# A recommendation tower on one core: the last table's one-hot pick for two tiles at a time, and one more tile whose rows SyncE fetches

## The diff under test

Table 26 is loaded in tile 0, between weight blocks 15 and 16 of the staging order (`TABLE_AFTER`), with five staging slots in place of four. It is then picked in every tile, so that no tile gathers it. The pick is made in the even tiles for two tiles at once: the one-hot is 125 x 8 x 256, made in two halves of the old size in steps 4 and 5, and the 16 matrix products have 256 columns and fill two places of the bank. ScalarE copies the second place apart (`copy_next`: the high part, and column 26 of the next tile's `emb`), VectorE makes its low part (`next_low`), and the odd tile's group 8 uses these.

SyncE fetches table 25's rows for tiles 4, 6, 9, 11 and 14; the row numbers are loaded once into SBUF and read into registers from there, 32 at a time. The loads of the context and of the one-hot's row numbers go from SyncE's queue to ScalarE's. The space for GpSimd's DMA descriptors goes from 4,096 to 2,048 bytes. Not shown in the diff are smaller widths: odd tiles copy two features of group 8 in place of three, `y` is 16 columns wide in place of 128 and is not cleared, and one column block less is turned for the pair products.

```diff
-    STAGES = 4
+    STAGES = 5
...
-    PICK_FROM = 2
+    TABLE_AFTER = 15
...
-    picked_t = ids_rows.rearrange("(t b) -> t b", b=P)
+    picked_t = ids_rows.rearrange("(t b) -> t b", b=2 * P)
...
-    FETCH_TILES = [5, 8, 11, 14]
-    FETCH_PARTS = [0, 48, 96, P]
+    FETCH_TILES = [4, 6, 9, 11, 14]
...
-    LOADED = 16
-    def picked_in(t):
-        return PICK_FROM <= t < LAST
-    def gathers_in(t, g):
-        return FEATS - (g == GROUPS - 1) * (picked_in(t) + (t in FETCH_TILES))
+    LOADED = 32
+    def picks_start(t):
+        return t % 2 == 0
+    def gathered_feats(t, g):
+        if g < GROUPS - 1:
+            return range(FEATS)
+        return [k for k in range(FEATS) if g * FEATS + k != PICKED
+                and not (g * FEATS + k == FETCHED and t in FETCH_TILES)]
...
-        STAGED = W1_CHUNKS + W2_PAIRS + TABLE_HALVES
+        STAGED = W1_CHUNKS[:TABLE_AFTER] + TABLE_HALVES + W1_CHUNKS[TABLE_AFTER:] + W2_PAIRS
+        EARLY = NF + len(TABLE_HALVES)
...
+        def staged_upto(f):
+            return f + len(TABLE_HALVES) * (f > TABLE_AFTER)
...
+        def next_bank_of(t):
+            return p_group[ORDER.index((t, GROUPS - 1)) % 2][:, FEATS, :]
+        def feats_in(t, g):
+            return FEATS if g < GROUPS - 1 or picks_start(t) else FEATS - 1
...
-                        fetch_ids[at:at + LOADED].unsqueeze(0), engines=[mybir.EngineType.SP], min_val=0, max_val=FETCH_ROWS - 1,
+                    fetch_ids_sb[t:t + 1, b:b + LOADED], engines=[mybir.EngineType.SP], min_val=0, max_val=FETCH_ROWS - 1,
...
+            sp.dma_start(fetch_ids_sb[:], fetch_ids.rearrange("(t b) -> t b", b=P)).then_inc(fetch_ids_loaded, 16)
...
+            sp.dma_start(pick_ids_first[:], picked_t[0].partition_broadcast(PICK_ROWS)).then_inc(pick_ids_loaded, 16)
...
-                load_ctx(t)
+                sp.dma_start(ctx_sb[:, t, :], ctx_t[:, t, :]).then_inc(ctx_loaded[t], 16)
...
-            sp.wait_ge(w_low_done, len(STAGED))
-            for t in range(PICK_FROM, TILES):
-                load_ctx(t)
-                if t < LAST:
-                    load_pick_ids(t)
-                if (t - 2) // 3 < len(FETCH_TILES):
-                    fetch_rows((t - 2) // 3, (t - 2) % 3)
+            sp.wait_ge(fetch_ids_loaded, 16)
+            for n in range(len(FETCH_TILES)):
+                for b in range(0, P, LOADED):
+                    fetch_rows(n, b)
...
                 for g in range(GROUPS):
...
-                    for k in range(gathers_in(t, g)):
+                    for k in gathered_feats(t, g):
...
+            def load_ctx(t):
+                act.wait_ge(ctx_used, t - 1)
+                act.dma_start(ctx_sb[:, t % 2, :], ctx_t[:, t, :]).then_inc(ctx_loaded[t % 2], 16)
+            def load_pick_ids(t):
+                act.wait_ge(w_low_done, len(STAGED))
+                act.wait_ge(pick_done, t)
+                act.dma_start(pick_ids[:], picked_t[t // 2].partition_broadcast(PICK_ROWS)).then_inc(pick_ids_loaded, 16)
+            def copy_next(t):
+                wait(act, group_used, t * GROUPS)
+                nc.scalar.activation(next_high[:], next_bank_of(t), ACT.Copy).then_inc(next_high_done, 1)
+                wait(act, round_done, t * ROUNDS)
+                nc.scalar.activation(emb[(t + 1) % 2][:, :, PICKED], next_bank_of(t), ACT.Copy).then_inc(next_copied, 1)
...
             def group_copies(t, g):
...
+                if g == GROUPS - 1 and picks_start(t):
+                    copy_next(t)
...
-                if t == 1 and n != "pairs" and NF + n < len(STAGED):
-                    weight_high(NF + n)
+                if t == 1 and n != "pairs" and EARLY + n < len(STAGED):
+                    weight_high(EARLY + n)
+                if n == 6 and 2 <= t + 1 < TILES:
+                    load_ctx(t + 1)
+                if n == 7 and t < LAST and picks_start(t + 1):
+                    load_pick_ids(t + 1)
...
             def group_low(t, g):
...
+                if g == GROUPS - 1 and picks_start(t):
+                    dve.wait_ge(next_high_done, t // 2 + 1)
+                    dve.wait_ge(next_copied, t // 2 + 1)
+                    nc.vector.tensor_tensor(next_low[:], next_bank_of(t), next_high[:].bitcast(F32),
+                                            ALU.subtract).then_inc(next_low_done, 1)
...
-            def make_pick(t):
-                dve.wait_ge(pick_ids_loaded[t % 2], ((t - PICK_FROM) // 2 + 1) * 16)
-                dve.wait_ge(w_low_done, len(STAGED))
-                wait(dve, pick_used, t - PICK_FROM)
+            def make_pick(t, half):
+                if half == 0:
+                    dve.wait_ge(pick_ids_loaded, (t // 2 + 1) * 16)
+                    wait(dve, pick_used, t // 2)
+                onehot, numbers = (pick, pick_ids) if t else (pick_first, pick_ids_first)
+                columns = slice(half * P, (half + 1) * P)
...
-                ids_b = pick_ids[t % 2][:].unsqueeze(1).broadcast_to([PICK_ROWS, PICK_CHUNKS, P])
-                nc.vector.tensor_tensor(pick[:], ids_b, rows, ALU.is_equal).then_inc(pick_done, 1)
+                ids_b = numbers[:, columns].unsqueeze(1).broadcast_to([PICK_ROWS, PICK_CHUNKS, P])
+                nc.vector.tensor_tensor(onehot[:, :, columns], ids_b, rows, ALU.is_equal).then_inc(pick_done, 1)
...
-                if n == 4 and PICK_FROM <= t < LAST:
-                    make_pick(t)
+                if n in (4, 5) and picks_start(t):
+                    make_pick(t, n - 4)
...
             def pick_rows(t, dst):
...
-                pe.wait_ge(pick_done, t - PICK_FROM + 1)
+                pe.wait_ge(pick_done, t + 2)
+                pe.wait_ge(w_low_done, TABLE_AFTER + len(TABLE_HALVES))
+                onehot = pick if t else pick_first
...
-                if g == GROUPS - 1 and picked_in(t):
-                    pick_rows(t, bank_of(t, g)[:, FEATS - 1, :])
+                if g == GROUPS - 1 and picks_start(t):
+                    pick_rows(t, p_group[ORDER.index((t, g)) % 2][:, FEATS - 1:FEATS + 1, :])
...
-                for k in range(gathers_in(t, g)):
+                for k in gathered_feats(t, g):
...
+                if g == GROUPS - 1 and not picks_start(t):
+                    pe.wait_ge(next_low_done, t // 2 + 1)
...
+                    if k < feats_in(t, g):
+                        high, low = emb_high[:, s % SPLIT, k, :], emb_low[:, s % SPLIT, k, :]
+                    else:
+                        high, low = next_high[:], next_low[:]
+                    last = three_passes(p_hid1[t % 2][:], high, low, w1_high[:, f, :], w1_low[:, f, :], f == 0, False)
...
-    nc = bacc.Bacc("TRN2", target_bir_lowering=False, num_devices=1, dynamic_dma_scratch_size=4096)
+    nc = bacc.Bacc("TRN2", target_bir_lowering=False, num_devices=1, dynamic_dma_scratch_size=2048)
```

More of the change, by code:

```diff
@@ L111, in later @@
                 return late.enter_context(nc.sbuf_tensor(name, shape, dt))
-            pick = later("pick", [PICK_ROWS, PICK_CHUNKS, P], F32R)
-            pick_ids = [later(f"pick_ids_{k}", [PICK_ROWS, P], I32) for k in range(2)]
+            pick = later("pick", [PICK_ROWS, PICK_CHUNKS, 2 * P], F32R)
+            pick_ids = later("pick_ids", [PICK_ROWS, 2 * P], I32)
             hid2 = later("hid2", [P, HID2], F32)
+        with nc.sbuf_tensor("y_rows", [TILES, P], F32) as y_rows:
+            pass
         stage_room = sb("stage_room", [P, STAGES, HID1])
@@ L156, in dlrm_tower @@
         ctx_loaded = [sem(f"ctx_loaded_{k}") for k in range(2)]
-        pick_ids_loaded = [sem(f"pick_ids_loaded_{k}") for k in range(2)]
+        pick_ids_loaded = sem("pick_ids_loaded")
+        next_high_done = sem("next_high_done")
+        next_copied = sem("next_copied")
+        next_low_done = sem("next_low_done")
+        fetch_ids_loaded = sem("fetch_ids_loaded")
         y_stored = sem("y_stored")
@@ L226, in diagonals @@
         def diagonals(first, rows):
-            return bass.AP(products, ROWS_Q + first * (ROWS_Q + 1),
+            return bass.AP(products, first * (ROWS_Q + 1),
                            [[WIDE * ROWS_Q, P], [ROWS_Q + 1, rows], [ROWS_Q, DELTAS]])
@@ L259, in load_weight, with fetch_rows @@
                 sp.dma_start(dst, src).then_inc(w_loaded[slot], 16)
[L261 to L265, removed]
+            def fetch_rows(n, b):
                 t = FETCH_TILES[n]
-                if part == 0 and n >= 2:
+                if b == 0 and n >= 2:
                     sp.wait_ge(group_transposed, FETCH_TILES[n - 2] * GROUPS + GROUPS)
-                for b in range(FETCH_PARTS[part], FETCH_PARTS[part + 1], LOADED):
-                    at = t * P + b
-                    _, rows = nc.values_load_multi_w_load_instructions(
-                        fetch_ids[at:at + LOADED].unsqueeze(0), engines=[mybir.EngineType.SP], min_val=0, max_val=FETCH_ROWS - 1,
-                        skip_runtime_bounds_check_because="ids are row numbers of the table")
-                    for k in range(LOADED):
```

(18 more changed lines are left out.)

51 lines of the change are left out of this document (28 added, 23 removed).

## The computation

```
e = stack([tbl_0[ids[:, 0]], ..., tbl_26[ids[:, 26]]], axis=1)          # 2048 x 27 x 128
pairs = einsum('bfd,bgd->bfg', e, e)[:, upper triangle without diagonal]  # 351 products
h = concat([e flat, pairs, dense_ctx])                                   # 3456 + 351 + 16
h = relu(h @ W_top1 + b_top1)      # 3823 -> 512
h = relu(h @ W_top2 + b_top2)      # 512 -> 256
y = h @ W_top3                     # 256 -> 1
```

## Where the time went without the edit

| | |
|---|---|
| time, three runs | 558.83 us median, 558.7 to 559.23 |
| the profiled execution | 559.26 us, span from first to last instruction 557.5 us |
| TensorE busy | 522.9 us, 94% of the span |
| GpSimd busy | 399.2 us, 72% |
| ScalarE, VectorE busy | 255.6 us and 243.9 us, 46% and 44% |
| DMA | 38.80 MB moved, mean 70 GB/s over the span |

### Its profile

How to read it: one execution, slowest core, us unless ns; L and a number is a source line. 1 busy time by engine, 2 the same in 40 slices (tenths; PEclk the granted TensorE clock), 3 DMA queues, 4 the chain that set the end, 5 groups by cost and what they waited for, 6 DMA issues and landing times.

```text
span 557.5 us, 12647 instructions
## 1 busy us (share of the span) xinstructions
PE 522.9 (94%) x4420; PEld 429.9 (77%) x4420; DVE 243.9 (44%) x491; ACT 255.6 (46%) x488; POOL 399.2 (72%) x419
## 2 busy tenths in 40 slices
PE   0769889999999999999999999999999999999996
PEld 0547668878788788888888888888888888888884
DVE  3563533436254352534435253443525344352544
ACT  3674545353353535435353543535354353533542
POOL 6777777777777777777777777777777777777600
PEclk9998999999999999999999999999999999999999
DMA  6784321212112112211212121221212122111100
GB/s 171 257 256 130 110 54 57 57 54 60 53 56 59 55 54 56 60 54 57 59 54 59 54 59 54 58 61 55 59 54 59 53 57 60 55 53 54 53 2 1
DMA packets 27041, 38.80 MB, mean 70 GB/s; under 512 B 12455, under 2 KB 16504, under 8 KB 26978
## 3 DMA queue, kind: packets, MB, share of 16 engines
q0 software_dynamic: 13280, 27.22, 17.6%
q1 hardware_dynamic: 13698, 10.77, 6.7%
HBM read 37.96 MB, written 0.01 MB: 68 GB/s over the span
## 4 chain that ended last, share of the span: by engine, by line
PE 72%; POOL 17%; issue 6%; DMA 3%; ACT 1%; DVE 0%; DVEq 0%; ACTq 0%; POOLq 0%
POOL gathered L320 17%; PE p_hid L668 17%; PE p_hid L670 16%; PE p_hid L669 16%; PE p_prod L735 10%; PE p_group L638 7%; DMA gathered<-tbl_dram,idx 3%; PE p_group L626 1%; PE p_group L625 1%; PE p_hid_t L700 1%; PE p_group L655 1%; DMA idx<-ids_dram 0%; ACT emb L351 0%; PE p_hid L735 0%; PE p_hid_t L735 0%
## 5 line engine op out<-in xcount | busy, mean ns | idle before, releaser
L320 POOL DMA_INDIRECT gathered<-tbl_dram,idx x415 | 399.0, 961 | 128.5 <-issue 118.9
L668 PE MATMUL p_hid<-w_high,emb_high 128*128 128x512 f32 x432 | 183.6, 425 | 0.0
L670 PE MATMUL p_hid<-w_high,emb_low 128*128 128x512 f32 x432 | 171.0, 396 | 0.0
L669 PE MATMUL p_hid<-w_low,emb_high 128*128 128x512 f32 x432 | 169.7, 393 | 0.0
L469 DVE TENSOR_TENSOR emb_low<-p_group,emb_high 128x384 fp32r<-128x384 f32 x144 | 80.3, 558 | 195.3 <-ACT emb L351 194.8
L344 ACT ACTIVATE emb_high<-p_group 128x384 fp32r<-128x384 f32 x144 | 70.7, 491 | 161.3 <-PE p_group L638 145.3
L351 ACT ACTIVATE emb<-p_group 128x384 f32<-128x384 f32 x144 | 125.4, 871 | 0.0
L638 PE MATMUL p_group<-identity,gathered 128*128 128x128 f32 x415 | 73.2, 284 | 28.8 <-DMA gathered<-tbl_dram,idx 28.8
L670 PEld LDWEIGHTS p_hid<-w_high,emb_low 128*128 128x128 f32 x432 | 81.7, 189 | 19.4
L669 PEld LDWEIGHTS p_hid<-w_low,emb_high 128*128 128x128 f32 x432 | 82.5, 191 | 12.9
L668 PEld LDWEIGHTS p_hid<-w_high,emb_high 128*128 128x128 f32 x432 | 82.1, 190 | 12.4
(11 more groups left out here) (73 smaller groups left out, 358.6 us busy)
## 6 DMA issues: line engine op xcount, KB each, us to landing
fetched<-tbl_dram SPq DMA_DIRECT2D x512, 0.5 KB
w_stage<-w_dense_dram SPq DMA_DIRECT2D x27, 256.0 KB, 3.6
gathered<-tbl_dram,idx POOLq DMA_INDIRECT x415, 2.5
pick_ids<-ids_rows_dram SPq DMA_DIRECT2D x13, 62.5 KB
w_stage<-w_pairs_dram SPq DMA_DIRECT2D x3, 252.0 KB
w_stage<-w_dram SPq DMA_DIRECT2D x2, 256.0 KB, 3.8
w_stage<-tbl_dram SPq DMA_DIRECT2D x2, 250.0 KB
ctx_sb<-ctx_rows_dram SPq DMA_DIRECT2D x16, 13.5 KB
```

Source lines behind the costliest of these rows:

```text
L320: pool.indirect_dma_start(gathered[:, slot, k, :], None, tables[f], bass.IndirectOffsetOnAxis(ap=idx[:, t, f:f + 1], axis=0),).then_inc(gr ...
L668: nc.tensor.matmul(dst, high, w_high, start=start, stop=False)
L669: nc.tensor.matmul(dst, high, w_low, start=False, stop=False)
L670: return nc.tensor.matmul(dst, low, w_high, start=False, stop=stop)
```

## A guess before measuring

GpSimd's gathers and TensorE were taken as tied, with gathers setting the pace after the change. Terms -3.75 - 3.07 + 0.17 - 0.27 = -6.92, plus 4.46 for one-hot holds, gave -2.46: 556.4 us, range 550.5 to 560.5.

## On the chip

The kernel now needs 0.95% less time.

The changed kernel takes 555.27 us (median of 5 runs, 554.47 to 555.96); the kernel before took 559.23 us on the same chip. The ratio is 0.9905, 95% interval 0.9879 to 0.993: about 1% faster. The forecast was 556.4 us in a range of 550.5 to 560.5. The profiled execution took 555.27 us, with a span of 553.3 us against 557.5 before.

The account below looks back on a forecast made before the run.

Parts of the forecast that it names:

- halves of the one-hot: VectorE's two halves in even tiles 0 to 12 hold gathers for 7.49 us, against 3.03 before: +4.46 us.
- TensorE's distance at (14,1): From the last gather's end to TensorE's first turn at tile 14, group 1: shrinks from 4.65 to 1.58, 3.07 us.
- the rest: pick, last copy: After (14,1): tile 14's pick costs TensorE 0.17 us more; ScalarE's last copy of two features saves 0.27 us.
- the gathers set the pace: GpSimd's gathers, at a pitch of 1.249 us, decide from start to end; TensorE catches up in each odd tile.
- the first half stands where the one-hot stands now, in a tile that reaches it as tiles 2 to 5 do: Ground for charging the first half in each even tile the same 0.70 us of held gather.
- a half above 0.8 us: Sign of a wrong prediction: one half of the one-hot costing GpSimd more than 0.8 us.
- Table in tile 0: Two more splits ahead of group 5 on ScalarE, 1.3 us, costed at nothing because TensorE waits for gathers there anyway.
- SyncE's rows: Fetching table 25's rows, 69 us for 128, issued before use and costed at nothing; late rows would stall group 8.
- x: What an even tile's two halves cost GpSimd; 1.07 us taken, the change in time being -9.95 + 7x.
- hardly hold: Rival: the halves hardly hold gathers, 0.23 to 0.8 us per even tile; 550.5 to 554.5 us; chance 0.17.
- the likeliest case: The forecast's own case, 0.8 to 1.26 us per even tile, 554.5 to 557.7 us; chance 0.47.
- Held in both orders: Rival: halves wait for a running gather, then hold the next, 0.80 us per half; 560.1 us, slower; chance 0.12.

Follow-up runs that it names:

- e3: Changed kernel with eight more TensorE products of 256 columns ahead of each pick, overwritten by it; 556.29 us, ratio 0.9942.
- e6: Changed kernel with the one-hot's row numbers loaded in step 2 of the odd tile before, in place of step 7; 556.13 us, ratio 0.9928.
- e1: Changed kernel with table 25's rows fetched for two tiles (4 and 9) in place of five; 555.52 us, ratio 0.9938.
- e12: Changed kernel with row numbers loaded in step 2 and three 32-column clearings on VectorE ahead of the first half; 553.73 us, ratio 0.9899.
- e5: Changed kernel with each one-hot half made by eight short instructions with one SBUF tensor and a scalar per partition; 554.28 us, ratio 0.9895.
- e10: Changed kernel with about 1.0 us of clearing on VectorE ahead of the first half in tiles 2 to 14; 556.78 us, ratio 0.995.
- e4: Kernel before with GpSimd's descriptor space halved to 2,048 bytes and nothing else; 560.34 us, ratio 1.0009.

## Looking back

### Why the prediction came out, point by point

**The time and its reason were right, one term was too large.** Set beside the forecast's sum:

| term | forecast | measured |
|---|---|---|
| three gathers fewer | -3.75 | -3.75 (369 to 366, at 1.249) |
| halves of the one-hot | +4.46 (7.49 - 3.03) | +1.39 (4.41 - 3.02) |
| other holds, first gather | 0 | +0.91 (0.81 + 0.10) |
| TensorE's distance at (14,1) | -3.07 | -2.63 |
| the rest: pick, last copy | -0.10 | -0.06 |
| sum | -2.46 | -4.14 |

- *That the gathers set the pace*: right. TensorE waits for them to the end, at the place named, and 6.7 us of additional work for it cost 1.1 (e3).
- *The halves, 1.07 us a pair*: this is the mis-sized term, 0.63 measured. The step that failed is "the first half stands where the one-hot stands now, in a tile that reaches it as tiles 2 to 5 do". The hold itself was as read: up to 0.82 us after the half. But what it costs follows from the phase, and tiles 2 to 5 had their phase from a distance of 1.58 to 1.77 us at (t,1), 22.0 us ahead of the one-hot; the change put the load of row numbers right there, the distance became 2.0 to 2.9, and the halves moved with it. With the distance back at 1.7 to 1.9 us, e6 lost 1.17 to 1.27 in tiles 8 to 12 and 0.81 on the average of all seven. The forecast named a half above 0.8 us as a sign of being wrong: the second of tile 0 cost 0.95 and the first of tile 8 1.03, and only the mean lies below. The forecast's remark that the second half's distance "hardly changes" held: 0.23 us behind a free first half, 0.35 behind a held one (1.97 and 1.30 against 0.945).
- *A remark of the forecast that was half the truth*: the hold is nothing where the one-hot starts behind a gather. This was read as a sign that TensorE was late; it is a place in which the phase is caught. Where `hid_low`, 11.18 us ahead of the one-hot, holds a gather until 0.82 us after its own end (91.91, 157.60, 221.84 and 416.07 us, 1.17 to 1.39 us each), the first half comes 0.00 to 0.04 us behind a gather in all four tiles; in tiles 8, 10 and 14, where it holds none, the first half holds one. In e3 `hid_low` holds a gather in each even tile from 2 on, and each first half comes 0.00 to 0.03 us behind one. e1 had the captured phase in all its tiles from 2 on, without a change of the halves. That `hid_low` is the cause was read from the traces, not tried.
- *Distance at (14,1)*: 2.01 in place of 1.58, from the load of row numbers (e6: 1.72). Moving it to ScalarE was costed at nothing; it costs 0.4 us there.
- *Picks*: 16 products of 256 columns, from 301.41 to 303.32 us in tile 8, 1.91 as forecast.
- *Table in tile 0*: the price was wrong, the cover right. The table's second half landed late, and the one-hot's second half stood behind it in VectorE's queue. ScalarE and TensorE:

```profile
31.81 0.63 ACT L350 ACTIVATE table_high<-w_stage 125x512 fp32r<-125x512 f32 x1 [3.15 <-DMA w_stage<-tbl_dram]
...
44.67 0.35 PE L669 MATMUL p_group<-pick_first,table_high 125*128 125x256 f32 x1 [3.23 <-issue]
```

  TensorE turns (1,0) at 50.45 us, 5 us later than before, not 1.3. It had caught up with the gathers by (4,1), its first wait, so the delay cost nothing.
- *SyncE's rows*: never late. SyncE waits for TensorE to release a buffer instead:

```profile
SPq L289 <- PE p_group L686: 39.5, 3, 33.6
```

- *The rivals*: by the sum of the halves alone, x came out as 0.63, which belongs to "hardly hold" (0.23 to 0.8); the 0.44 us at the distance and 0.91 us of other holds brought the time back into the range of the likeliest case (554.5 to 557.7). That it lies there, and not below, is luck: two errors of opposite sign. "Held in both orders" is out: a half that starts behind a gather takes 1.22 us (e12, tile 8). The Trainium skill, "SBUF — State Buffer", section "Who interferes with whom", has the later of two such instructions blocked for the whole of the earlier one; the traces bear that out for a gather behind a half, from 0.06 us on, and show at most 0.08 us for a half near a gather. The remark of the Trainium skill in the same section, that an instruction with at most one SBUF input does not contend, is made for those outside VectorE's two-port performance modes. The short instructions of e5 do hold gathers, each for at most some 0.12 us; no run here shows in which mode they ran.

### What to carry to other kernels

Where two engines have nearly the same total, add up the end as the last tied event of the one that paces, plus the distance, plus the rest, and check this sum in each trace: it tells a change of pace from a change of phase. A hold that depends on where two independent streams meet has no price of its own; look for what fixes the phase (here a landing 22 us earlier), and expect any edit upstream, even of 0.1 us, to move it by more than the effect one wants to measure. Where an instruction holds the other engine until it ends, several short ones in its place bound what a hold can cost (0.3 us against 3.2 in tiles 2 to 12), whatever the phase.

### What was not expected of the hardware

The hold begins within some hundredths of a microsecond, and not at one fixed point: a gather that starts 0.05 us into a 1.22 us VectorE instruction with two SBUF tensors took 0.94 us in one run (e10, tile 2) and 2.01 in another (e4, tile 11), and one that starts 0.06 us into it 1.98. The copy into `pairs` (0.48 us) and the short instructions of e5 (0.28 us), with one large SBUF tensor each, hold a gather in the same way, up to 0.82 us after their end. Also not expected was that a 125 KB load over 125 partitions from another queue delays the landing of a gather near it by some 0.3 to 1.2 us (distance 2.0 to 2.9 us at (t,1) where TensorE waits, against 1.7 without the load). The gather started from 0.7 us ahead of the load to 0.5 us behind it, and the longest distance, 2.93 us in tile 10, belongs to one that started 0.46 us ahead of it.
